# Another order of jobs, places, gathers and splits in the first layer's routed feed-forward

### Which function is being tuned?

```python
x = x + 0.5 * _L0_ffn_ref(_layernorm(x), ...)      # stage A
x = x + _L0_attn_ref(_layernorm(x), ...)           # stage B
x = x + 0.5 * _L0_ffn_ref(_layernorm(x), ...)      # stage C
x = x + 0.5 * _L1_ffn_ref(_layernorm(x), ...)      # stage D
x = x + _L1_attn_ref(_layernorm(x), ...)           # stage E
x = x + 0.5 * _L1_ffn_ref(_layernorm(x), ...)      # stage F

def _L0_ffn_ref(input_emb, W1, b1, W2, b2, Wr, br):    # 8 experts, hidden 512, top 2
    route_w = softmax(einsum('bsd,de->bse', input_emb, Wr) + br)
    _, topk_idx = top_k(route_w, 2)
    routed = route_w * one_hot(topk_idx, 8).sum(-2)
    routed = routed / routed.sum(-1, keepdims=True)
    h = relu(einsum('bsd,edh->ebsh', input_emb, W1) + b1[:, None, None, :])
    expert_out = einsum('ebsh,ehd->ebsd', h, W2) + b2[:, None, None, :]
    return einsum('bse,ebsd->bsd', routed, expert_out)
```

### Which lines change?

The places of jobs 1 and 2 are found before the first job is worked on, and the second dense layer of block 1 lies between them. The splits of experts 4 to 7 move ahead of `route`. `all_first` of block 2 moves behind job 1, the other dense pieces move one or two jobs later, and within a job they come after the next job's `turn` and `low`. GpSimd issues gather j + 3 before scatter j. In stages D and F each group's rounded copy follows its plain copy at once.

```diff
@@ job_order
             yield from seconds(0, 2, 3)
             yield "place", (0,)
+            yield "slots", (1,)
+            yield from seconds(1, 0, 1)
+            yield "place", (1,)
             yield "job_experts", ()
+            yield "slots", (2,)
+            yield from seconds(1, 2, 3)
+            yield "place", (2,)
             yield "gate_turn", ()
-            yield from seconds(1, 0, 1, 2, 3)
-            for e in range(4, E):
-                yield "split", (e,)
-            yield "all_first", (2,)
-            yield "slots", (1,)
             yield "weights", (0,)
             yield "turn", (0,)
-            yield "place", (1,)
             yield "low", (0,)
+            yield "bias", (0,)
+            yield "all_evict", (0,)
             yield "weights", (1,)
-            between = {0: [("bias", (0,)), ("all_evict", (0,)), ("slots", (2,)), ("place", (2,)), ("bias", (1,)), ("all_evict", (1,))],
-                       1: seconds(2, 0, 1), 2: seconds(2, 2, 3) + [("all_evict", (2,)), ("all_first", (3,))],
-                       3: [("bias", (2,))], 4: seconds(3, 0, 1), 5: seconds(3, 2, 3) + [("all_evict", (3,)), ("bias", (3,))]}
+            yield "slots", (3,)
+            between = {0: [("bias", (1,)), ("all_evict", (1,))], 1: [("all_first", (2,))], 2: seconds(2, 0, 1),
+                       3: seconds(2, 2, 3) + [("all_evict", (2,))], 4: [("all_first", (3,)), ("bias", (2,))],
+                       5: seconds(3, 0, 1), 6: seconds(3, 2, 3) + [("all_evict", (3,)), ("bias", (3,))]}
             for j in range(NJ):
                 yield "first", (j,)
-                yield from between.get(j, [])
-                if j == 0:
-                    yield "slots", (3,)
                 if j + 3 < NJ:
                     yield "place", (j + 3,)
                 if j + 1 < NJ:
                     yield "turn", (j + 1,)
                     yield "low", (j + 1,)
+                yield from between.get(j, [])
                 yield "second", (j,)
@@ GpSimd, routed_jobs
                 for j in range(NJ):
-                    scatter(j)
                     if j + 3 < NJ:
                         gather(j + 3)
+                    scatter(j)
@@ ScalarE, turned
                     A(xT[:, g, 0:T], src, ACT.Identity, **affine).then_inc(s_xT, 1)
-                if split:
+                    if split and mode == 2:
+                        A(xTh[:, g], src, ACT.Identity, **affine).then_inc(s_xTh, 1)
+                if split and mode != 2:
                     for g in range(4):
                         A(xTh[:, g], psum[g][:], ACT.Identity, **affine).then_inc(s_xTh, 1)
@@ VectorE, routed_jobs
                     tt(xTl[:, c], xT[:, c, 0:T], xTh[:, c].bitcast(F32), ALU.subtract).then_inc(s_xTl, 1)
+                for e in range(4, E):
+                    split(e)
                 route(0, no)
```

### What does the profiler show before the change?

How to read it: one execution, slowest core, us unless ns; L and a number is a source line. 1 busy time by engine, 2 the same in 40 slices (tenths; PEclk the granted TensorE clock), 3 DMA queues, 4 the chain that set the end, 5 groups by cost and what they waited for, 6 DMA issues and landing times.

```text
span 1213.8 us, 17102 instructions
## 1 busy us (share of the span) xinstructions
PE 884.7 (73%) x5599; PEld 727.3 (60%) x5599; DVE 754.7 (62%) x2499; ACT 449.0 (37%) x907; POOL 415.1 (34%) x433
## 2 busy tenths in 40 slices
PE   4778876269999977888760667998289446578982
PEld 4777765136666667787650366898144343467972
DVE  6556562748888855465637777462564977774632
ACT  2445664006666533466740014354100011133541
POOL 1135665323332221356752011477200011004673
PEclk9889898569999987798995878999689788769996
DMA  8411122433322144011225012252500000032444
GB/s 257 122 24 38 49 50 37 138 115 94 103 65 79 44 121 125 25 37 47 51 41 158 0 43 58 37 102 73 169 0 1 0 1 1 1 83 45 92 78 130
DMA packets 106592, 82.93 MB, mean 68 GB/s; under 512 B 26020, under 2 KB 88904, under 8 KB 106504
## 3 DMA queue, kind: packets, MB, share of 16 engines
q1 hardware_dynamic: 92168, 57.72, 16.3%
q0 software_dynamic: 10112, 22.02, 9.3%
q10 hardware_dynamic: 4224, 2.10, 0.7%
HBM read 51.00 MB, written 32.90 MB: 69 GB/s over the span
## 4 chain that ended last, share of the span: by engine, by line
PE 48%; DVE 20%; POOL 9%; issue 9%; DMA 7%; ACT 5%; SPq 1%; ACTq 0%; POOLq 0%; DVEq 0%
PE psum_all L1286 4%; POOL sums L841 4%; PE psum_all L1178 3%; DMA big<-rows,job_take 3%; PE psum_all L1198 3%; PE psum_all L1166 3%; PE psum_all L886 3%; PE psum_all L1011 3%; PE psum_all L935 3%; DVE small L1568 2%; POOL big L829 2%; PE psum_all L1055 2%; PE psum_all L917 2%; PE psum_all L1264 2%; PE psum_all L1296 2%
## 5 line engine op out<-in xcount | busy, mean ns | idle before, releaser
L858 POOL TENSOR_TENSOR rstd<-veps,mhalf 128x8 f32<-128x8 f32 x20 | 35.2, 1762 | 299.1 <-DVE veps L1575 299.1
L796 POOL DMA_INDIRECT big<-rows,job_take x88 | 88.8, 1009 | 122.3 <-DVEq L1670 98.1
L1905 DVE CUSTOM_DVE_ANT_0 masked<-psum_all,mask_row 128x512 bf16<-128x512 f32 (+3 forms) x256 | 113.1, 487 | 24.6 <-PE psum_all L1178 24.5
L807 POOL DMA_INDIRECT sums<-big,job_put x88 | 87.0, 989 | 94.1 <-DVE big L1710 76.8
L1479 ACT ACTIVATE big<-psum_all 128x512 f32<-128x512 f32 (+1 forms) x192 | 89.1, 530 | 67.2 <-PE psum_all L1166 66.5
L1416 ACT ACTIVATE big<-psum_all,b1T 128x256 f32<-128x256 f32 (+1 forms) x208 | 96.3, 504 | 39.5 <-PE psum_all L919 35.4
L1011 PE MATMUL psum_all<-w,big 128*128 128x128 f32 x704 | 98.1, 299 | 2.9 <-issue 2.1
L829 POOL DMA_INDIRECT big<-rows,take_at x70 | 68.5, 979 | 86.6 <-DVEq L1827 67.1
L1011 PEld LDWEIGHTS psum_all<-w,big 128*128 128x128 f32 x704 | 93.1, 213 | 5.2 <-issue 5.2
L1386 ACT ACTIVATE big<-psum_all 128x384 f32<-128x384 f32 (+2 forms) x144 | 65.1, 473 | 63.6 <-PE psum_all L1038 58.9
L841 POOL DMA_INDIRECT sums<-big,put_at x70 | 69.9, 998 | 41.3 <-DVE big L1842 21.2
(11 more groups left out here) (312 smaller groups left out, 2460.2 us busy)
## 6 DMA issues: line engine op xcount, KB each, us to landing
sums<-mask_row SPq DMA_DIRECT2D x8, 1024.0 KB, 7.4
w<-in_L_ffn_moe_w_dram SPq DMA_DIRECT2D x30, 256.0 KB, 3.5
big<-in_L_ffn_W_dram SPq DMA_DIRECT2D x28, 256.0 KB, 4.7
big<-sums SPq DMA_DIRECT2D x24, 256.0 KB, 5.0
rows<-xn SPq DMA_DIRECT2D x16, 256.0 KB, 5.4
bigr<-qaug SPq DMA_DIRECT2D x16, 256.0 KB, 2.7
big<-sums ACTq DMA_DIRECT2D x8, 256.0 KB, 6.1
qaug<-xTh SPq DMA_DIRECT2D x6, 256.0 KB, 3.0
```

What stands on the lines that cost most here:

```text
L796: pool.indirect_dma_start(jxg[k % 3][:, i], None, rows_d, bass.IndirectOffsetOnAxis(job_take[:, j, i:i + 1], 0)).then_inc(s_jxg[k % 3], 16)
L807: pool.indirect_dma_start(sums_d, bass.IndirectOffsetOnAxis(job_put[:, j, i:i + 1], 0), jy[k % 2][:, i], None).then_inc(s_jsum[k % 2], 16)
L1905: V.tensor_tensor_reduce(masked[:, k % 2, 0:w], psum[k % 3][:, 0:w], mask_row[:, T - w:T], 1.0, -3.0e38, ALU.add, ALU.max, mrow[n_ % 2][:, ...
```

### How fast was the old version?

| | |
|---|---|
| median of 3 runs | 1208.78 us (1206.98 to 1214.46) |
| profiled execution | 1215.53 us, span 1213.8 us |
| TensorE busy | 884.7 us (73%) |
| VectorE busy | 754.7 us (62%) |
| ScalarE busy | 449.0 us (37%) |
| GpSimd busy | 415.1 us (34%) |
| chain that ended last | PE 48%, DVE 20%, POOL 9%, issue 9%, DMA 7%, ACT 5% |
| mean granted TensorE clock | 0.86 |
| first gather to last scatter, stage A | 44.8 to 210.7 us |

### Faster or slower?

New time over old: 0.9592, so faster.

The changed kernel took 1160.19 us (median of 3 runs, 1157.77 to 1164.19) against 1208.78 us: a ratio of 0.9592, interval 0.9526 to 0.9658, 48.6 us less. The profiled execution has a span of 1158.4 us where it was 1213.8.

A forecast was written before the change was run, and what follows sets the result against it. No compute engine was held full in the job passes' back part; the scatter delayed refills, and GpSimd's issues would bound next. Sum: 2 x 13 + 2 x 5 + 2 x 3 = 42 us off 1208.8, 1167 us, range 1148 to 1192.

The forecast's parts named there:

- The scatter in the loop of the buffers: Back part of each first-layer job pass: gather first takes 2.6 us out of the buffer loop, about 79 us for 92.
- GpSimd's issues as the new limit: Back part of a job pass, after gather first: 58 issues of 1.3 us, about 75 us, bound it, TensorE behind.
- The places of jobs 1 and 2 in a row: Front of each first-layer pass: removes 5.5 us of slot waits, gathers start 5 and 15 us sooner; within an 8 us gain.
- The dense layer of block 2, off the way of the first job: Front of each first-layer pass: this dense layer leaves the first job's way, counted within the 8 us for early places.
- The splits ahead of routing, as a loss of 2.8 us per pass: Front of each first-layer pass: four splits, 4.4 us, ahead of routing where VectorE had 1.6 us to spare: 2.8 us lost.
- The copies of the second layer: Second layer's two passes: copies between the transposes let dense layer and routing start about 3 us sooner, twice.
- The strongest rival: Whole kernel: later routing, lower clock, gather waits becoming GpSimd waits; about 1212 us. Chances: within 1% 0.07, slower 0.02.
- The largest term: First layer's two passes: gather before scatter takes 13 us off each, 2 x 13 us in the sum.
- The 5 us net per pass for the front: Front of each first-layer pass: 8 us gained by early places, less 2.8 us lost to splits ahead of routing.

### Why was the prediction right, and which of its steps were not?

The kernel went from 1208.8 to 1160.2 us (ratio 0.9592, 0.9526 to 0.9658); 1167 us had been forecast, with 1148 to 1192 as range. The main cause is the order of work in the two routed job passes of the first layer, whose length from first gather to last scatter fell from 165.8 and 164.9 us to 138.7 and 137.8. Nearly half of the gain is GpSimd's loop alone: with the gather of job j + 3 issued ahead of the scatter of job j, and nothing else changed, the kernel took 1189.6 us where the kernel before took 1212.1 beside it (ratio 0.9822, 22.5 us less). With everything but the loop it took 1188.6 us (23.5 us less). Of this, 8.4 us are the order of copies in the second layer (1203.7 us with it alone), and the rest, about 15 us, is the new list of jobs.

- **The scatter in the loop of the buffers.** The forecast was 13 us per pass: a scatter puts 2.6 us between a freed buffer and its refill, TensorE waits 17.7 us for rows in the back part, and the next limit is GpSimd's issues of 1.3 us each. Alone it shortened the passes by 14.2 and 12.4 us, and TensorE's wait for rows in the first pass fell to 8.3 us. The mechanism was right. The size was near: 26 us were forecast for both passes and the whole kernel gained 22.5 (17 to 26 by the interval of the ratio). The second pass also ran at a granted clock of 0.94 instead of 0.90; the same pass with its code unchanged took 160.6 us at 0.94, and against that the loop gave 8.1 us there.
- **GpSimd's issues as the new limit.** In the changed kernel GpSimd issues one transfer every 1.3 us from 113.7 us on, with only 0.30 us between them, where before it had stood idle for up to 2.1 us ahead of a job's scatters (120 to 199 us). With one of each job's two scatters left out the kernel took 1143.9 us (ratio 0.9454) and TensorE's wait for rows fell from 11.0 to 4.1 us. This is shown. The Trainium skill, "Perfetto Trace Analysis", section 'What "DMA-bound" means', names this case: an issuing engine's track that is solid DMA slices, where the slice is the making of descriptors, not the moving of data. The trace agrees: a gather occupies GpSimd for 0.99 us and lands 3.3 us (median) after its issue, while the DMA engines are busy a quarter of the time (share 0.24).
- **The places of jobs 1 and 2 in a row.** A place is the finding of the rows that a job gathers. The forecast gave 8 us per pass to the early places, for TensorE's 5.5 us of waits for slots and for gathers that start 5 and 15 us sooner, and to a dense layer out of the way of the first job. This step failed as it was put. The gathers did start 7 and 13 us sooner, but the first job began only 0.9 us sooner (57.3 for 58.2 us), and with the places in a row and the rest as before the kernel took 1208.2 us (ratio 0.9994): TensorE then stood 6.9 us before the first job, which waited for weights behind the splits, and 2.8 us for the next slots behind evictions. The places pay only together with the rest of the list: putting them back in the changed kernel made it 1175.8 us, 15.6 us more (12.6 in the profiled spans). Putting the dense pieces back ahead of the next job's turn made it 1169.6 us (9.4 us more, 8.6 in the spans, with intervals of the ratio that just touch); that was no term of the forecast at all. Which other part must be there for the places to count was not isolated. One candidate was moved alone by no run: the bias and the eviction of dense block 0, which the new list has ahead of the first job and not, as the other dense pieces, later.
- **The dense layer of block 2, off the way of the first job.** It was counted in the same 8 us. Put back ahead of the first job, it made no difference that is shown (1165.3 us, ratio 0.9632, 0.9588 to 0.9677, which overlaps the changed kernel's), though a loss of some 5 us is not excluded.
- **The splits ahead of routing, as a loss of 2.8 us per pass.** The splits divide expert weights into high and low parts. With them ahead, the first gather came 2.7 us later, 47.5 for 44.8 us, as forecast. But it was no loss of the whole: with the splits behind the places the first gather came 3.4 us sooner, and the first job 2.0 us later, since its weights need them; 1162.9 us, the same within the noise. A delay on one path was charged without asking what else the first job waits for.
- **The copies of the second layer.** Forecast 3 us twice. From square root to first gather it took 26.7 us for 30.3, so 3.6 us twice, and alone they brought 8.4 us (ratio 0.9923, 0.9894 to 0.9953). Right, and slightly under-sized.
- **The clock.** The strongest rival feared that denser work would lower the granted clock, and the sum had no term for it. It rose: from 64 to 186 us of the first pass it was 1.00 where it had been 0.94 and 0.95. Around the first job TensorE stands still less: 1.6 and 2.4 us ahead of it and 0.2 us behind its first layer, where it had been 3.2 us ahead and 2.7 and 2.8 us behind. The granted clock from 60 to 73 us was 0.96 instead of 0.76, and the second layer of the first job, 16 matmuls, took 1.95 us instead of 3.58. In the whole kernel the same 5599 matmuls kept TensorE busy 864.9 us instead of 884.7. How much of these 19.8 us the kernel's time gained is not shown, as no run holds the clock; a pass whose code was the same took 164.9 us at 0.90 and 160.6 us at 0.94.

So the total came near partly by luck. The largest term was right. The 5 us net per pass for the front were made of a gain that the places alone do not give and of a loss that was none, and the new list gave about 15 us in both passes where 10 were forecast, through parts that had no term: the dense pieces behind the next job's turn and, by an amount that is not shown, the higher clock.

### What carries over to other kernels?

In a ring of buffers, look at what the issuing engine does between the event that frees a buffer and its refill: work that nobody waits for (here the scatter, 2.6 us) goes behind the refill, and it pays although the engine issues just as much. Moving the start of one chain earlier pays only if that chain is what the consumer waits for last; list all that the first consumer needs (rows, weights, splits, slots) before giving it a price, and expect that a part of a reordering can be worth nothing alone (1208.2 us for 1207.6) and over 12 us beside the other parts. When the issuing engine has become the limit, the number of its issues sets the time: here leaving out one scatter of two in each job, which gives up half of the jobs' rows, took another 16 us away.

### What did the runs show of the hardware?

- An indirect transfer of 128 rows costs GpSimd 0.94 to 1.23 us and 0.30 us until the next, whether 576 bytes a row are gathered or 512 scattered. Four per job made a floor of 5.2 us a job; at this floor TensorE, with a granted clock of 1.00, was busy 52.4 of 66 us.
- In the changed kernel, whose issues mostly stand back to back, a gather lands later after its issue: median 3.3 us (2.5 to 4.1) against 2.8 us (2.4 to 5.0) before. From 120 to 186 us of the first pass the medians are 3.5 and 3.3 us; that the denser issues are the cause is not shown. The Trainium skill, "DMA: Bandwidth & Descriptors", section "Anatomy of one DMA — SWDGE (gpsimd) path", gives about 2.0 us fixed plus the bytes at 436 GB/s; an estimate by it for 73.7 KB would be 2.2 us, and the traces lie above it in both kernels.
- The same 704 matmuls kept TensorE busy 98.1 us in the kernel before and 86.7 us in the changed one, whose mean granted clock was 0.88 instead of 0.86.
